# Two-layer graph attention on one core: unpacking half units, and converts spread at 3.75 per chunk

**Profile.** The page is one execution under the profiler, slowest core; times in us unless marked ns, Lnnn a source line. Parts: engine busy times, 40 slices in busy tenths (PEclk is TensorE's granted clock), DMA queues, the critical chain, the costliest instruction groups (busy, mean ns, idle before and its releaser), DMA issues.

```text
span 1322.4 us, 47568 instructions
## 1 busy us (share of the span) xinstructions
PE 1142.1 (86%) x20810; PEld 1107.7 (84%) x20810; DVE 1202.2 (91%) x2079; ACT 1116.2 (84%) x1347; POOL 318.6 (24%) x520
## 2 busy tenths in 40 slices
PE   2739999989988999898999752999899999999997
PEld 2529988889888998888989642999899989999997
DVE  6699989989899898998999869989999999999997
ACT  2287998988988898798898746999999999999995
POOL 4345445544445454444430000000000000000000
PEclk9759999999999999999999985999999999999999
DMA  9999999999999999999993020000101010000001
GB/s 170 213 221 209 210 216 210 208 216 210 215 209 209 214 209 215 204 209 215 198 203 76 17 59 0 2 27 2 35 2 34 2 35 10 26 15 22 18 3 25
DMA packets 126831, 158.46 MB, mean 120 GB/s; under 512 B 58912, under 2 KB 59040, under 8 KB 126624
## 3 DMA queue, kind: packets, MB, share of 16 engines
q0 software_dynamic: 73728, 134.25, 54.6%
q1 hardware_dynamic: 52896, 21.11, 6.9%
HBM read 285.25 MB, written 4.26 MB: 219 GB/s over the span
## 4 chain that ended last, share of the span: by engine, by line
PE 36%; DVE 23%; DMA 21%; issue 7%; ACT 4%; POOL 1%; DVEq 0%; ACTq 0%; SPq 0%
PE psum L1334 33%; DMA stream<-in_adj_dram 20%; DVE toggle L989 5%; DVE work L994 5%; DVE work L958 4%; DVE stream L728 2%; ACT stream L593 2%; PE psum L1226 2%; DVE toggle L971 2%; ACT toggle L576 2%; PE psum L1314 1%; POOL stream L670 1%; PE psum L1248 0%; ACT sums L593 0%; DVE work L826 0%
## 5 line engine op out<-in xcount | busy, mean ns | idle before, releaser
L576 ACT ACTIVATE toggle<-s_row,steep_d 128x1024 uint8<-128x1024 f32 x907 | 962.9, 1160 | 83.8 <-PE psum L1334 83.0
L1334 PE MATMUL psum<-parts_d,toggle 128*128 128x130 f16 x8192 | 974.6, 222 | 55.2 <-DVE work L994 54.6
L1334 PE MATMUL psum<-parts_g,work 128*128 128x130 f16 x8192 | 973.7, 221 | 0.0
L1334 PEld LDWEIGHTS psum<-parts_d,toggle 128*128 128x128 fp8e4 x8192 | 800.2, 98 | 63.2 <-DVE work L994 57.0
L1334 PEld LDWEIGHTS psum<-parts_g,work 128*128 128x128 fp8e4 x8192 | 807.9, 99 | 6.7 <-issue 1.9
L670 POOL DMA_DIRECT2D stream<-in_adj_dram x512 | 317.3, 638 | 352.7 <-PE psum L1226 335.6
L989 DVE TENSOR_TENSOR toggle<-work,toggle 128x1024 int32<-128x1024 int32 x256 | 311.5, 1217 | 17.6 <-ACT toggle L576 14.7
L994 DVE TENSOR_TENSOR work<-work,toggle 128x1024 int32<-128x1024 int32 x256 | 311.1, 1215 | 0.8
L728 DVE TENSOR_SCALAR stream<-stream 128x1024 bf16<-128x1024 bf16 x512 | 209.6, 423 | 57.7 <-DMA stream<-in_adj_dram 56.3
L958 DVE TENSOR_SCALAR work<-words 128x1024 uint16<-128x1024 uint16 (+1 forms) x512 | 188.4, 420 | 0.9 <-PE psum L1334 0.8
L1226 PE MATMUL psum<-pack_w,stream 128*128 128x8 bf16 x4096 | 128.7, 167 | 43.5 <-DVE stream L728 41.1
(11 more groups left out here) (134 smaller groups left out, 319.9 us busy)
## 6 DMA issues: line engine op xcount, KB each, us to landing
stream<-in_adj_dram POOLq DMA_DIRECT2D x512, 256.0 KB, 16.2
s_row<-s_scratch SPq DMA_DIRECT2D x16, 512.0 KB, 5.8
toggle<-in_x_dram SPq DMA_DIRECT2D x4, 512.0 KB, 6.8
x_tile<-in_x_dram SPq DMA_DIRECT2D x8, 256.0 KB, 17.6
x_scratch<-y_tile SPq DMA_DIRECT2D x8, 256.0 KB, 15.6
stream<-x_scratch SPq DMA_DIRECT2D x4, 512.0 KB, 5.6
stream<-x_scratch SPq DMA_DIRECT2D x8, 256.0 KB, 4.4
out_dram<-stream SPq DMA_DIRECT2D x7, 256.0 KB, 2.6
```

The costliest lines, as they stand in the source:

```text
L576: ins = nc.scalar.activation(tog[L][:, c % TOG, j, :], row, ACT.Relu, scale=STEEP, bias=steep_d[:, t:t + 1])
L1334: ins = nc.tensor.matmul(psum[:, bank, COLS[third]:COLS[third + 1]], mask.bitcast(FP8), parts[e][:, t, :, :].rearrange("p k h -> p (k h)") ...
```

**Starting point.**

| what | value |
|---|---|
| time of the profiled execution | 1324.15 us |
| its span in the trace | 1322.4 us |
| TensorE matmul / VectorE / ScalarE busy | 86% / 91% / 84% of the span |
| streaming queue (software_dynamic) | 134.25 MB |
| wait before `convert` for the streamed data, whole span | 56.3 us |
| chain that ended last | PE 36%, DVE 23%, DMA 21% |

**Task.**

```python
def layer(x, adj, W, a):
    h = jnp.maximum(_layernorm(x, axis=-1), 0.0)
    Wh = h @ W
    e = leaky_relu((Wh @ a[:64])[:, None] + (Wh @ a[64:])[None, :], 0.2)
    attention = softmax(where(adj > 0, e, -9e15), axis=1)
    return x + elu(attention @ Wh)

x = layer(x, adj, W0, a0)
x = layer(x, adj, W1, a1)
```

**Patch.**

- Chunk n of layer 0 now takes its steps at 15/4 = 3.75 per chunk and no longer 31/8 = 3.875. With 56 steps packed first, the last step falls to chunk 121, where it fell to chunk 117.
- From unit 16 of 32 on, layer 0 is unpacked in halves of two chunks each. One half is 8 operations on half as many elements, four of them in each of two chunks; it is done in the two chunks before it is needed, and waits only for its own octet.
- The semaphores count half units, and the masks of chunks 0 and 2 of a unit wait for their half.

The centring of layer 1's x stays in chunk 121 and after; the order inside a chunk (converts first, centring last) stays too.

```diff
@@ -54,6 +54,7 @@
     FIRST = 56
     RING = 16
     LAG = 3
+    HALVES_FROM = 16
     OWN_BANKS = 2
     H = F + 1
     PARTS = 2
@@ -79,7 +80,7 @@
 
     def packed_before(n):
 
-        return min(ALL, FIRST + n * 31 // 8)
+        return min(ALL, FIRST + n * 15 // 4)
 
     def steps_at(n):
 
@@ -942,24 +943,25 @@
                     dve.sem_inc(gen_y[L], 1)
                     assert done[0] == GEN_STEPS, done[0]
 
-            def unpack(L, g, u, b0, b1):
+            def unpack(L, g, u, b0, b1, h=None):
 
                 n = chunk(L, g, (u - 1) * CPU)
                 if b0 == 0 and not (isinstance(g, int) and n <= 0):
                     dve.wait_ge(chunk_used, n + TOG)
                 gt, ut = GTS[L], UTS[L]
+                tiles = slice(0, ut) if h is None else slice(h * ut // 2, (h + 1) * ut // 2)
                 half = CPU * BLOCK
-                w = words[:, u * ut:(u + 1) * ut, bass.ds(g * (gt * WPT), gt * WPT)].rearrange(
+                w = words[:, u * ut + tiles.start:u * ut + tiles.stop, bass.ds(g * (gt * WPT), gt * WPT)].rearrange(
                     "p t (k m) -> p t k m", k=gt)
                 b_out = work[:, (u % UNPACKED) * half:(u % UNPACKED + 1) * half].bitcast(U16).rearrange(
-                    "p (t k b m) -> p t k b m", t=ut, k=gt, b=8)
+                    "p (t k b m) -> p t k b m", t=ut, k=gt, b=8)[:, tiles]
                 for b in range(b0, b1):
                     up = 6 - b
                     ins = nc.vector.tensor_scalar(
                         b_out[:, :, :, b, :], w, abs(up), MARKS,
                         ALU.logical_shift_left if up >= 0 else ALU.logical_shift_right, ALU.bitwise_and)
                 if b1 == 8:
-                    ins.then_inc(unpacked, 1)
+                    ins.then_inc(unpacked, 2 if h is None else 1)
 
             def own_signs(L, g, c):
 
@@ -983,8 +985,8 @@
                     dve.wait_ge(signs_dve, own_up_to(L, g, c))
                 between(0)
                 dve.wait_ge(sign_ready, n + 1)
-                if c % CPU == 0:
-                    dve.wait_ge(unpacked, g * (CHUNKS[L] // CPU) + ((LAYER[L] + c) // CPU + 1))
+                if c % CPU in (0, CPU // 2):
+                    dve.wait_ge(unpacked, g * (CHUNKS[L] // 2) + ((LAYER[L] + c) // 2 + 1))
 
                 nc.vector.tensor_tensor(pos, edge, pos, ALU.bitwise_and).then_inc(anded, 1)
                 between(1)
@@ -1100,14 +1102,24 @@
                     if c == 15:
                         finish(L, g, 7)
 
-            def words_of(u):
-
-                dve.wait_ge(stored, 2 * (u + 1) + 2)
+            def words_of(octet):
+
+                dve.wait_ge(stored, octet + 3)
+
+            def unpack_halves(n):
+
+                h = 0 if n % CPU >= CPU // 2 else 1
+                u = n // CPU + 1 - h
+                if HALVES_FROM <= u < ALL // (2 * STEPS):
+                    b0 = n % 2 * 4
+                    if b0 == 0:
+                        words_of(2 * u + h)
+                    unpack(0, u // (CHUNKS[0] // CPU), u % (CHUNKS[0] // CPU), b0, b0 + 4, h)
 
             def group(L, g, first, last=False):
                 if first:
                     if L == 0:
-                        words_of(0)
+                        words_of(1)
                     unpack(L, 0, 0, 0, 8)
                 for c in range(CHUNKS[L]):
 
@@ -1127,9 +1139,13 @@
                     masks(L, g, c, between)
                     b0, b1 = SLICES[c % CPU]
                     over = c + CPU >= CHUNKS[L]
-                    if b0 < b1 and not (over and last):
+                    halves = False
+                    if L == 0:
+                        unpack_halves(chunk(0, g, c))
+                        halves = chunk(0, g, c) // CPU + 1 >= HALVES_FROM
+                    if b0 < b1 and not (over and last) and not halves:
                         if L == 0 and b0 == 0:
-                            words_of(chunk(0, g, c) // CPU + 1)
+                            words_of(2 * (chunk(0, g, c) // CPU) + 3)
                         if over:
                             unpack(L, g + 1, 0, b0, b1)
                         else:
```

**Estimate beforehand.** Layer 0 was taken as bound by the adjacency stream until the last convert, then by VectorE; about 1 us gained at the first centring, less 0.5 us for the last unit's halves, gave 1324.7 us, range 1317 to 1332.

**Effect.** Run time stayed within half a per cent, down by 0.22%.

The changed kernel takes 1321.56 us (median of 20 runs, 1318.38 to 1325.74) against 1324.28 us of the kernel before in the same runs (1320.66 to 1329.10). The ratio is 0.9978, 95% interval 0.9968 to 0.9988: some 3 us faster, a little over the 0.2% that the prediction drew as the border of "no change"; the interval reaches to both sides of that border.

What follows compares the result with a forecast made beforehand.

Steps and rivals of the forecast that it cites:

- no change: Whole kernel: time within 0.2% of the kernel before, chance 0.45.
- The stream binds, and its end stays: Layer 0 until the last convert: bound by the adjacency stream, bytes unchanged, last convert staying near 703.5 us.
- The new work fits into VectorE's idle time: VectorE under layer 0's stream: some 23 us of new work meet about 52 us of idle time and fit.
- The slip: Last convert of layer 0: expected 2 to 3 us later, as the part with the halves has little time over.
- The gain is given back at the centring: After the last convert: VectorE stands some 11 us until x is loaded; first centring at 717 us instead of 718.15.
- The halves: Unpacking in layer 0: 128 more operations, a half at 0.2 us, 8 us in all; the last unit's take 0.5 us.
- The sum: Whole kernel: about 1 us gained at the first centring, 0.5 us of it taken by the last unit's halves; 1324.7 us.
- faster: Whole kernel: faster than the kernel before by over 0.2%, chance 0.28.
- The way to end slower: Layer 0: VectorE cannot hold 3.75 converts per chunk beside halves, last convert slips 8 us, about 1330 us; slower, chance 0.27.

**Why the prediction was right in its mechanism, and off in two sizes.**

**The main cause.** Four of layer 0's chunks move into time in which VectorE waited for the stream of the adjacency, and chunk 121 is masked 13.90 us earlier. Two thirds of that are lost at once. The last step is now converted in the chunk that ends with the centring of layer 1's x. That x is loaded by SyncE, which first waits for the last pack, so VectorE stands still for 9.04 us, and the kernel comes out only some 3 us faster (1321.56 us against 1324.28). With the centring three chunks later and the residual tile, the next thing in SyncE's queue, loaded ahead of the last pack, the same kernel took 1310.66 us against 1324.54, a ratio of 0.9905, where the change by itself has 0.9978. Nearly all of that difference, 0.73% or 9.7 us, is the wait: from the last convert to the first step on the last group's sums that kernel took 37.36 us (706.52 to 743.88), 9.99 us less than the changed one (704.24 to 751.59). The late centring made in the kernel before, where nothing waits, shortens the same stretch by 0.88 us, so some 9.1 us are left for the wait.

**The stream binds, and its end stays: right.** The prediction said that the bytes and the end of the stream stay. The rates of the slices did, and the last convert moved from 703.51 to 704.24 us.

**The new work fits into VectorE's idle time: right.** The prediction put 23 us of work against 52 us of idle time and expected the last convert 2 to 3 us later. The wait for the stream over the span fell by 17.9 us, from 56.3 to 38.4. The slip is not settled by one trace: it was 0.73 us in the profiled execution, but in the three other runs with this pace and the halves the last convert starts at 704.96 us (centring moved alone), 706.19 us (residual tile moved alone) and 706.52 us (both moved), 1.5 to 3.0 us after the 703.51 us of the kernel before. In the last two, 256 KB more are loaded while the stream still runs.

**The gain is given back at the centring: right; from the last convert's start it took 9.46 us and not 11.** The prediction let VectorE stand still some 11 us, for TensorE's chunk, the pack and a load of 6.9 us. TensorE's chunk, the pack and SyncE's issue took 4.97 us from the start of the last convert to the start of the loads. The first centring could start 4.49 us after that, less than the 6.9 us, which is the median of three loads where the first centring needs only the first of them. Together that is 9.46 us, 0.42 us of it the convert itself and 9.04 us the wait. This is the first mis-sized term. TensorE stood still too: it ran no matmul from 709.00 to 718.00 us, and its granted clock, 1.00 (2.4 GHz) from 704 to 709 us, was 0.50 (1.2 GHz) from 713.70 to 723.00 us and 1.00 again from 728 us. No cost of that shows: VectorE was idle for 0.6 us of the 29.3 us from the first centring to the first mask operation of chunk 127, and from there to the sums of the last group it took 8.57 us, against 8.58 before.

**The halves: near in sum, too low at the end.** The prediction estimated 8 us of extra unpacking, and 0.5 us of it after the last convert. With the halves alone VectorE was busy unpacking 10.3 us longer (198.7 us against 188.4). From the first centring to the last masks of layer 0 the kernel takes 29.32 us (713.70 to 743.02) and took 27.52 us before (718.15 to 745.67), 1.8 us more: behind the wait now stand five groups of four halves, 4.45 us, where eight whole operations took 2.94 us. The term counted the four groups of the last unit and left out the fifth, the end of the unit before it; it is the second mis-sized one. With the halves alone, at the old pace, the kernel took 1326.77 us against 1324.90, a ratio of 1.0011 (0.9998 to 1.0023).

One half operation takes 288 ns where a whole one takes 421 ns, 68% of the time for 50% of the elements; from the two, an estimate of the fixed part of 2 x 288 - 421 = 155 ns. The Trainium skill, in "VectorE: DVE Perf Modes", section "The TRN2 errata", says that VectorE pays a fixed latency per instruction between SBUF and SBUF, with a measured fixed term of about 150 cycles; at the 0.96 GHz it states that is an estimate of 156 ns. The trace agrees, for the duration of one operation. In a row an operation costs less, because its start overlaps the end of the one ahead: four halves took 0.89 us and not 1.15, and the 128 more operations cost 10.3 us, 80 ns each.

**The sum.** Predicted: 1.15 us won at the centring ("about 1"), 0.5 us lost to the halves, so some 0.6 us. Measured in the profiled executions: 4.45 us won at the centring, 1.8 us lost, so 2.65 us by the last masks of layer 0. The terms that were off are the time from the last convert to the centring (11 us forecast, 9.46 measured) and the halves at the end (0.5 and 1.8 us). These two nearly cancel, 1.5 us too much against 1.3 too little, and that is luck. What is left is the slip (2.5 us forecast, 0.73 in this trace), which moves by as much from run to run. The time of 1321.56 us lies 3.1 us under the 1324.7 us predicted; 0.9 us of that is the kernel before, taken as 1325.22 us from three runs, with a median of 1324.28 us in the twenty. The ratio of 0.9978 lies just past the 0.2% at which "faster" begins, with an interval on both sides of it; the likeliest of the three outcomes was given as "no change".

**What the prediction did not see.** A second load hangs on the same event. With the centring moved alone, VectorE waited 10.10 us for the residual tile of group 6, and the kernel took 1321.96 us, as fast as the changed one. With that tile's load moved alone the wait before the centring stayed (8.96 us), and the kernel took 1321.93 us. The wait was read as one of the centring; it is one of SyncE's queue.

**The way to end slower did not come.** The prediction feared that VectorE cannot hold 3.75 converts per chunk beside the halves; it held them. Without the halves it did not: with 3.75 converts and whole units it stood 15.7 us before unpacks over the span, for words not yet stored, the last convert slipped to 713.32 us, and the kernel took 1333.40 us against 1324.90.

**What stays open.** In the profiled executions layer 0 is 2.66 us shorter, and the span 5.3 us. From the first step on the last group's sums to the end of the span, in which nothing was changed, it took 568.15 us before and 565.51 us after; eight traces lie between 565.1 and 569.4 us, so single traces can't place 2 us there. The late centring in the kernel before measured a ratio of 0.9978 (1323.22 us), and its last group's sums start only 0.28 us earlier; part of the 1310.66 us may therefore be the late centring itself. Against that kernel the changed one with both moves is still 12.6 us faster.

**What to carry to other kernels.**

When work is pulled under a stream, look at what starts with the stream's last byte: here the chunk that holds the first consumer of the next loads was done 13.90 us sooner, the loads started no sooner (709.21 us, and 708.48 before), and 9.04 us went back. Moving that consumer only uncovers the next one in the same issue queue (10.10 us); loads that do not need the event belong ahead of the wait for it. Here only both moves together took the wait away. A finer unit of work costs something each time (10.3 us for 128 more operations here), and that is only free where the engine would have waited: 7.5 us of it fell into such waits, and some 2 us were paid at the end.

**What was not expected of the hardware.**

- The stream's rate did not react to VectorE's load here. With the wait before converts at 24.4 or 12.5 us in the 260 us from 400 us on, the eight slices there show 198 to 215 GB/s before and 197 to 215 GB/s after.
- The same program of layer 1, from the last group's sums of layer 0 to the end, took between 565.1 and 569.4 us in eight traces. A difference of 2 us between two single executions says nothing here.
